# Value products in two row groups, idle products between TensorE's waits, and the conditioner's second weight in 32 loads

## The chip, the cores and the metric

The kernel runs on the 8 cores of one Trainium2 chip. Each core computes its own 16 of the 128 sequences, all with the same weights, and no core talks to another. The time is that of the slowest core, in microseconds (us) on the device, as the median of several runs.

## The reference

A batch of 128 sequences of 64 tokens with 256 features, and one conditioning vector of 256 for each sequence. Two layers:

```python
# layer 0: a mixer of rank 8, whose factors are computed from the conditioning vector
h = gelu(layernorm(cond) @ W1 + b1)
a1, b1_, a2, b2_ = split(h @ W2 + b2, 4)          # W2 is 256 x 8192, 8.4 MB; each factor 256 x 8 per sequence
y = gelu((x @ a1) @ b1_)
x = ((y @ a2) @ b2_) + x
# layer 1: a transformer block with FiLM
h = rmsnorm(x) * (1 + scale1(cond)) + shift1(cond)
att = softmax((h @ q_w + q_b) @ (h @ k_w + k_b).T / 16) @ (h @ v_w + v_b)
x = x + att @ proj_w + proj_b
h = rmsnorm(x) * (1 + scale2(cond)) + shift2(cond)
x = x + gelu(h @ mlp_w1 + mlp_b1) @ mlp_w2 + mlp_b2
```

## The kernel before, in words

Each core holds its tokens transposed (features on the partitions) in NCH = 4 chunks of 256 tokens, that is 4 sequences each, and KT = 2 tiles of 128 features. Every engine runs a list of steps written out by hand; the order of the calls is the order in which that engine works, and semaphores join the lists. All loads are issued by SyncE into one queue, in this order: the conditioner's head, the second conditioner weight `cond_w` (L347, 16 loads of 512 KB with 4 KB for each partition, in four quarters m with x after the first), the first film weight, qk, v and proj, and then, once the first factor is done, mlp_w1, the second film weight (L355) and mlp_w2.

TensorE's list (from L1026): `factor(m, k, odd)` (L873) makes the rank factors as the parts of `cond_w` land; between them stand `a_transpose`, `to_rank`, `order_b`, `from_rank` (L886, L899, L908, L916), which apply them to x twice. `film_products` (L929) and `film_transpose` make scale and shift. `score_weights` and `value_weights` (L834) fold q_w with k_w, and v_w with proj_w; `bias_products` (L857) and `bias_transpose` fold the biases. Per chunk: `mean_square` (L942) sums the squares over the partitions, `keys` (L949), `values` (L965), `score_products` (L975, two sequences at a time in two column groups), `probs_transpose` (L983, 64x64 blocks), `attend` (L990). A matmul in the source is two records in the trace for 32-bit operands.

`attend(c)` multiplies 128 tokens, two sequences, at once: `pt_sb` holds their transposed probabilities on the diagonal of a 128x128 block whose other two quarters were cleared by GpSimd (L396). `attended(c)` (L701) adds the result to x on VectorE. Between the engines a chunk of a norm goes: ScalarE `square` (L448), VectorE `square_sum` (L649), TensorE `mean_square`, ScalarE `inv_rms` (Ln and Exp, L454 and L457), VectorE `norm_film` (L655 and L658, with the product of GpSimd's `gain`, L392). The softmax goes: VectorE `row_max` (L680 to L686), ScalarE `exp_scores` (L473), VectorE `normalize` (L690, L692), TensorE `probs_transpose`, ScalarE `probs_evacuate` (L484), TensorE `attend`. In between, `high` (ScalarE) and `low` (VectorE) split the MLP's weights in two parts of reduced precision, and `high_h2` and `low_h2` its input. The MLP is then `up(n)` (to ps_q) and `down(n)` (to ps_c), 16 tiles of three products each (L800 to L802).

## Time and profile before

| | us |
|---|---|
| median of 3 runs | 127.69 (127.67 to 127.78) |
| the profiled execution | 128.06 |
| its span on the slowest core (core 5) | 126.3 |
| spans of the other cores | 121.7 to 125.6 |
| TensorE busy on core 5 | 109.0 |
| VectorE, ScalarE, GpSimd busy | 57.3, 57.9, 11.9 |
| moved from and to memory by a core | 15.15 MB |

[...]

```profile
PE   0498679789979949999999759999999999999990
DVE  1620011000115855968657697193884328333452
ACT  4520000025613457597776878699994222223200
PEclk9999999999999996899999995999999999999999
DMA  1898999999999940000000000000000004000004
```

The first 45 us are filled with transfers; TensorE is full from 47 us on but for one place near 73 us. [...] The length of a record of TensorE tells its clock too: eight records of `factor` take 0.64 us at full clock and 1.08 at half.

### The profile page before, as it was taken

The numbers are of one execution on the slowest core, as the hardware profiler recorded it, in microseconds if no ns is written. First come the engines' busy times: TensorE is split into PE (matmuls) and PEld (weight loads), VectorE is DVE, ScalarE is ACT, GpSimd is POOL, SyncE is SP. The second block draws the span as 40 slices with busy tenths as digits, with TensorE's granted clock in tenths as the row PEclk, the third lists the DMA queues.
The fourth block names the chain that finished last, engine by engine and source line by source line (L and its number), as shares of the span: only waits on it lengthen the run. The fifth ranks groups of instructions, "written<-read, shape, count | busy, mean of one in ns | idle before, by whom it ended". The sixth has DMA issues, their size and how long they took to land.

```text
span 126.3 us, 1855 instructions; the slowest of 8 cores (121.7 to 126.3 us)
## 1 busy us (share of the span) xinstructions
PE 109.0 (86%) x686; PEld 77.6 (61%) x686; DVE 57.3 (45%) x135; ACT 57.9 (46%) x124; POOL 11.9 (9%) x26
## 2 busy tenths in 40 slices
PE   0498679789979949999999759999999999999990
PEld 0473133134427718877788448888888888888860
DVE  1620011000115855968657697193884328333452
ACT  4520000025613457597776878699994222223200
POOL 6000000000030940000007003300000000000000
PEclk9999999999999996899999995999999999999999
DMA  1898999999999940000000000000000004000004
GB/s 39 203 298 275 343 354 319 341 359 357 315 352 340 344 191 13 3 5 3 0 0 0 5 0 0 0 0 0 0 0 0 5 0 166 0 0 0 3 0 166
DMA packets 4088, 15.15 MB, mean 120 GB/s; under 512 B 472, under 2 KB 488, under 8 KB 3696
## 3 DMA queue, kind: packets, MB, share of 16 engines
q1 hardware_dynamic: 4080, 15.04, 36.0%
q8 instruction: 5, 0.08, 0.3%
q14 instruction: 3, 0.02, 0.1%
HBM read 13.99 MB, written 1.05 MB: 119 GB/s over the span
## 4 chain that ended last, share of the span: by engine, by line
PE 57%; DMA 30%; SPq 5%; DVE 4%; issue 1%; ACT 0%
DMA film_raw<-film 17%; DMA stream<-cond_w 13%; PE ps_c L949 7%; PE ps_q L801 6%; PE ps_q L800 6%; PE ps_q L802 6%; PE ps_q L965 6%; PE ps_c L802 6%; PE ps_c L801 6%; PE ps_c L800 6%; PE ps_c L990 3%; SPq L347 3%; PE ps_c L942 2%; PE ps_c L975 2%; DVE gz L720 1%
## 5 line engine op out<-in xcount | busy, mean ns | idle before, releaser
L503 ACT ACTIVATE x_sb<-ps_q,head_sb 128x512 f32<-128x512 f32 x16 | 11.1, 695 | 17.0 <-PE ps_q L802 17.0
L873 PE MATMUL ps_q<-stream,hid 128*32 128x256 f32 x128 | 13.9, 550 | 2.5 <-DMA stream<-cond_w 2.4
L800 PE MATMUL ps_q<-h_hi,w_hi 128*128 128x512 f32 x32 | 13.0, 407 | 0.0
L711 DVE TENSOR_TENSOR gelu_lo<-x_sb,gelu_hi 128x512 fp32r<-128x512 f32 x16 | 11.0, 691 | 4.3 <-ACT x_sb L503 3.1
L801 PE MATMUL ps_q<-h_hi,w_lo 128*128 128x512 f32 x32 | 12.7, 397 | 0.0
L802 PE MATMUL ps_q<-h_lo,w_hi 128*128 128x512 f32 x32 | 12.6, 393 | 0.0
L801 PE MATMUL ps_c<-gelu_hi,w_lo 128*128 128x512 f32 x32 | 12.5, 389 | 0.0
L802 PE MATMUL ps_c<-gelu_lo,w_hi 128*128 128x512 f32 x32 | 12.5, 389 | 0.0
L800 PE MATMUL ps_c<-gelu_hi,w_hi 128*128 128x512 f32 x32 | 12.4, 389 | 0.0
L392 POOL TENSOR_TENSOR stream<-stream,film_sb 128x512 f32<-128x512 f32 x8 | 8.7, 1103 | 33.5 <-DVE stream L701 30.2
L873 PEld LDWEIGHTS ps_q<-stream,hid 128*32 128x32 f32 x128 | 3.7, 135 | 10.8 <-DMA stream<-cond_w 6.9
L614 DVE COPY a_sb<-ps_c 128x256 f32<-128x256 f32 x2 | 0.8, 425 | 20.4 <-PE ps_c L886 20.4
L949 PE MATMUL ps_c<-stream,g_sb 128*128 128x256 f32 x32 | 9.1, 436 | 0.0
L965 PE MATMUL ps_q<-vp_sb,stream 128*128 128x257 f32 x32 | 7.8, 386 | 0.0
L949 PEld LDWEIGHTS ps_c<-stream,g_sb 128*128 128x128 f32 x32 | 6.7, 215 | 1.1
L708 DVE CAST gelu_hi<-x_sb 128x512 fp32r<-128x512 f32 x8 | 3.4, 426 | 8.8 <-ACT x_sb L503 8.8
L800 PEld LDWEIGHTS ps_q<-h_hi,w_hi 128*128 128x128 f32 x32 | 6.3, 196 | 1.3
L802 PEld LDWEIGHTS ps_q<-h_lo,w_hi 128*128 128x128 f32 x32 | 6.1, 192 | 1.3
L801 PEld LDWEIGHTS ps_q<-h_hi,w_lo 128*128 128x128 f32 x32 | 6.2, 192 | 1.2
L801 PEld LDWEIGHTS ps_c<-gelu_hi,w_lo 128*128 128x128 f32 x32 | 6.0, 188 | 1.3
L800 PEld LDWEIGHTS ps_c<-gelu_hi,w_hi 128*128 128x128 f32 x32 | 6.0, 188 | 1.3
L802 PEld LDWEIGHTS ps_c<-gelu_lo,w_hi 128*128 128x128 f32 x32 | 6.0, 188 | 1.2
(122 smaller groups left out, 172.1 us busy)
## 6 DMA issues: line engine op xcount, KB each, us to landing
stream<-cond_w SPq DMA_DIRECT2D x16, 512.0 KB, 17.1
stream<-mlp_w SPq DMA_DIRECT2D x2, 1024.0 KB, 22.2
x_sb<-x_t SPq DMA_DIRECT2D x1, 1024.0 KB, 13.1
film_raw<-film SPq DMA_DIRECT2D x2, 512.0 KB, 19.9
out_t<-gz SPq DMA_DIRECT2D x4, 256.0 KB, 2.1
qk_sb<-qk_t SPq DMA_DIRECT2D x1, 512.0 KB, 19.1
vp_in_sb<-v_t_proj SPq DMA_DIRECT2D x1, 512.0 KB, 19.3
head_sb<-cond_head SPq DMA_DIRECT2D x1, 306.0 KB, 3.3
```

The costliest lines, as they stand in the source:

```text
L347: sp.dma_start(w2c_sb(m)[:, k, odd], w2c_d[m, k, odd]).then_inc(w2c_in[m][k][odd], 16)
L392: pool.tensor_tensor(per_seq(to), per_seq(x1[c]), of_film(f, 0, c), ALU.mult).then_inc(gain_done[f], 1)
L503: act.activation(gelu_f[:, n % UR, :], u_slot[n % UR][:, :], ACT.Gelu, bias=cols["mlp_b1"][:, j:j + 1]).then_inc(gelu_done, 1)
L708: dve.tensor_copy(gelu_hi[:, n % UR, :], gelu_f[:, n % UR, :]).then_inc(gelu_hi_done, 1)
L711: dve.tensor_tensor(gelu_lo[:, n % UR, :], gelu_f[:, n % UR, :], f32(gelu_hi[:, n % UR, :]), ALU.subtract).then_inc(gelu_lo_done, 1)
L800: pe.matmul(outp, w_hi, r_hi, start=start, stop=False)
L801: pe.matmul(outp, w_lo, r_hi, start=False, stop=False)
L802: return pe.matmul(outp, w_hi, r_lo, start=False, stop=stop)
L873: last = pe.matmul(factor_ps[m][32 * g:32 * g + 32, :], hid[:, k, odd, :], w2c_sb(m)[:, k, odd, g, :], start=False, stop=ends)
L949: last = pe.matmul(half(ps_c[c], e), g_sb[:, k, e * P:(e + 1) * P], h1[c][:, k, :], start=(k == 0), stop=(k == KT - 1))
L965: last = pe.matmul(v_ps[c][j], h1[c][:, k, j * P:(j + 1) * P], vp_sb[:, k, :], start=(k == 0), stop=(k == KT - 1))
L990: last = pe.matmul(ps_c[c][:, d * C + j * P:d * C + (j + 1) * P], v_sb[c][:, j, d * P:(d + 1) * P], pt_sb[c][:, j, :], start=True, stop=True)
```

## The change

- `attend(p)` works on a pair of chunks. Each sequence has its own product: 64 tokens of the contraction, in one of two row groups of the array, 64 columns, and the two sequences of a product go to two banks, ps_c of the pair. It waits for both chunks' probabilities. `pt_sb` holds them without zeros, so GpSimd's clearing is gone, and `probs_evacuate` is one instruction. `attended` reads the two banks through one pattern and is four instructions a chunk instead of two, after the whole pair.
- `keep_busy(n)` makes n products of ones with the identity, 128 columns, into a part of ps_q[0] that nothing reads; 21 of them stand among the factors, five ahead of `probs_transpose(3)` and one behind it.
- `cond_w` comes in 32 loads of 256 KB with 2 KB for each partition; a `factor` waits for both of its loads.
- The order changes around the first keys: on TensorE `mean_square(0, 0)` ahead of `value_weights`, and `keys(0)` and `mean_square(0, 1)` ahead of the second film products; on ScalarE `inv_rms(0, 0)` ahead of `square(0, 1)`; on VectorE `norm_film(0, 0)` ahead of `square_sum(0, 1)` and `bias_evacuate`, and `low(1, 1)` behind `attended(3)`.

```diff
-    w2c_d = dram("cond_w2", [4, KT, 2, P, R // 2, D])
+    w2c_d = dram("cond_w2", [4, KT, 2, 2, P, R // 4, D])
...
-        ps_c = [ctx.enter_context(nc.psum_tensor(f"ps_c{c}", [P, BANK], F32)) for c in range(NCH)]
+        ps_chunks = ctx.enter_context(nc.psum_tensor("ps_c", [P, NCH, BANK], F32))
+        ps_c = [ps_chunks[:, c, :] for c in range(NCH)]
...
+        def attended_ps(c, k, j):
+            at = (c % PC) * C + k * P + j * T
+            return ps_chunks[:, PC * (c // PC):PC * (c // PC + 1), at:at + T]
...
-                        sp.dma_start(w2c_sb(m)[:, k, odd], w2c_d[m, k, odd]).then_inc(w2c_in[m][k][odd], 16)
+                        for h in range(2):
+                            sp.dma_start(w2c_sb(m)[:, k, odd, h * R // 4:(h + 1) * R // 4],
+                                         w2c_d[m, k, odd, h]).then_inc(w2c_in[m][k][odd], 16)
...
-            pool.wait_ge(factor_mm, 4)
-            for c in range(NCH):
-                pool.memset(pt_sb[c][:, :, :], 0.0).then_inc(pt_cleared, 1)
...
             def probs_evacuate(c):
                 act.wait_ge(pt_turned, c + 1)
-                act.wait_ge(pt_cleared, NCH)
-                for w in SEQS:
-                    act.activation(pt_sb[c][w, :, w], ps_c[c][w, 0:TT * T].rearrange("p (j q) -> p j q", j=TT),
-                                   ACT.Copy).then_inc(pt_out, 1)
+                act.activation(flat(pt_sb[c]), ps_c[c][:, 0:TT * T], ACT.Copy).then_inc(pt_out, 1)
...
             g_evacuate()
+            inv_rms(0, 0)
             square(0, 1)
-            inv_rms(0, 0)
             vp_evacuate()
...
             def attended(c):
-                dve.wait_ge(att_mm, c + 1)
+                dve.wait_ge(att_mm, PC * (c // PC + 1))
...
                 for k in range(KT):
-                    dve.scalar_tensor_tensor(x1[c][:, k, :], half(ps_c[c], k), att_bias[:, k:k + 1],
-                                             x1[c][:, k, :], ALU.add, ALU.add).then_inc(x2_done, 1)
+                    for j in range(TT):
+                        x1_j = x1[c][:, k, j * P:(j + 1) * P].rearrange("p (w q) -> p w q", q=T)
+                        dve.scalar_tensor_tensor(x1_j, attended_ps(c, k, j), att_bias[:, k:k + 1], x1_j, ALU.add,
+                                                 ALU.add).then_inc(x2_done, 1)
...
             mixed(3)
+            norm_film(0, 0)
             square_sum(0, 1)
             bias_evacuate()
-            norm_film(0, 0)
+            square_sum(0, 2)
+            bias_vectors()
             film_evacuate(1)
-            bias_vectors()
-            square_sum(0, 2)
             low(0, 0)
...
             low_h2(0)
-            low(1, 1)
             low_h2(1)
             attended(2)
             attended(3)
+            low(1, 1)
...
-                pe.wait_ge(w2c_in[m][k][odd], 16)
+                pe.wait_ge(w2c_in[m][k][odd], 32)
...
-            def attend(c):
-                pe.wait_ge(pt_out, len(SEQS) * (c + 1))
-                for d in range(KT):
-                    for j in range(TT):
-                        last = pe.matmul(ps_c[c][:, d * C + j * P:d * C + (j + 1) * P], v_sb[c][:, j, d * P:(d + 1) * P],
-                                         pt_sb[c][:, j, :], start=True, stop=True)
-                last.then_inc(att_mm, 1)
+            def attend(p):
+                pe.wait_ge(pt_out, PC * (p + 1))
+                for i in range(PC):
+                    for d in range(KT):
+                        for j in range(TT):
+                            for n, w in enumerate(SEQS):
+                                c = PC * p + i
+                                at = i * C + d * P + j * T
+                                last = pe.matmul(ps_c[PC * p + n][:, at:at + T], v_sb[c][w, j, d * P:(d + 1) * P],
+                                                 pt_sb[c][w, j, :], start=True, stop=True)
+                    last.then_inc(att_mm, 1)
...
+            def keep_busy(n, ps=ps_q[0]):
+                for _ in range(n):
+                    pe.matmul(ps[:, 0:P], ones_f[:, :], ident[:, :], start=True, stop=True)
...
                     factor(0, k, odd)
+            pe.wait_ge(const_done, 1)
+            keep_busy(2)
             a_transpose(0)
+            keep_busy(2)
             to_rank(0)
...
                     factor(1, k, odd)
+                    keep_busy(2)
             order_b(0)
+            keep_busy(1)
             factor(2, 0, 0)
             from_rank(0)
             factor(2, 0, 1)
+            keep_busy(2)
             factor(2, 1, 0)
             factor_open(3)
+            keep_busy(1)
             factor(2, 1, 1)
+            keep_busy(2)
...
             factor(3, 1, 0)
+            keep_busy(1)
             factor(3, 1, 1)
+            keep_busy(2)
             order_b(1)
...
             score_weights()
+            mean_square(0, 0)
             value_weights()
-            mean_square(0, 0)
             bias_products()
+            keys(0)
+            mean_square(0, 1)
+            bias_transpose()
             film_products(1)
-            bias_transpose()
-            mean_square(0, 1)
-            keys(0)
             mean_square(0, 2)
+            values(0)
             film_transpose(1)
-            values(0)
             keys(1)
...
             attend(0)
-            attend(1)
...
             mean_square(1, 1)
+            keep_busy(5)
             probs_transpose(3)
-            attend(2)
-            attend(3)
+            keep_busy(1)
+            attend(1)
```

## Rows read from the trace of the kernel before

**Rows 1.** Spans of the cores and their mean granted clock.

```profile
core 0: 125.1 us, clock 0.932
...
core 3: 125.6 us, clock 0.959
...
core 5: 126.3 us, clock 0.973
```

**Rows 2.** Chain that ended last, core 5: start us, us, engine, tile, line, records.

```profile
25.77 20.94 DMA film_raw<-film
...
48.17 3.19 PE ps_c L949 x8
...
53.86 1.73 PE ps_c L949 x8
...
61.11 0.38 PE ps_c L983 x8
...
63.80 0.62 PE ps_c L975 x16
...
64.42 1.98 PE ps_c L990 x16
...
70.96 0.30 DVE peak L680
...
75.40 0.27 ACT stream L484
...
76.02 2.07 PE ps_c L990 x8
```

**Rows 3.** TensorE on core 5, in order of time.

```profile
36.14 0.64 PE L873 MATMUL ps_q<-stream,hid 128*32 128x256 f32 x8 [0.43 <-DMA stream<-cond_w]
...
38.49 1.15 PE L916 MATMUL ps_c<-y_sb,b_sb 32*128 32x256 f32 x16
...
43.31 0.59 PE L942 MATMUL ps_c<-row,ones_f 128*128 128x256 f32 x2
...
47.55 0.62 PE L942 MATMUL ps_c<-row,ones_f 128*128 128x256 f32 x2
...
73.43 0.45 PE L983 MATMUL ps_c<-ident,stream 64*64 64x64 f32 x8 [1.51 <-DVE stream L692]
```

**Rows 4.** Windows of core 3 (us, busy, PEclk, DMA), then TensorE on core 0.

```profile
36.00:40.00 4.00, 3.50 (x34) 1.88 (x36) 0.29 (x1) 0.77 (x2) 1.07 (x4) 0.59 1.02 358
...
35.91 0.64 PE L873 MATMUL ps_q<-stream,hid 128*32 128x256 f32 x8 [1.25 <-DMA stream<-cond_w]
...
50.92 1.89 PE L949 MATMUL ps_c<-stream,g_sb 128*128 128x256 f32 x8
```

**Rows 5.** VectorE on core 5: square_sum, ends of the first two norm_film.

```profile
41.09 0.43 DVE L649 TENSOR_TENSOR row<-sq 128x256 f32<-128x256 f32 x1
...
46.18 0.69 DVE L658 TENSOR_TENSOR stream<-stream,film_sb 128x512 f32<-128x512 f32 x1
...
51.01 0.69 DVE L658 TENSOR_TENSOR stream<-stream,film_sb 128x512 f32<-128x512 f32 x1
```

**Rows 6.** Core 5: weight loads of the first attend pair; attended.

```profile
64.34 1.86 PEld L990 LDWEIGHTS ps_c<-stream 128*128 128x128 f32 x16
...
76.44 0.87 DVE L701 SCALAR_TENSOR_TENSOR stream<-ps_c,att_bias,stream 128x256 f32<-128x256 f32 x2
```

**Rows 7.** Transfers: two stretches of core 5, and SyncE's issues of cond_w.

```profile
10.00:44.00 34.00, 29.30 (x243) 12.92 (x246) 6.14 (x16) 7.45 (x15) 3.83 (x7) 1.00 0.99 338
...
124.00:125.00 1.00, 0.00 (x0) 0.00 (x0) 0.00 (x0) 0.00 (x0) 0.00 (x0) 1.00 0.97 369
...
L347 SPq DMA_DIRECT2D stream<-cond_w x16: 347/664/3169, 2.2 to 17.2; - x16
```

**Rows 8.** First record of up(0), on core 3 and on core 0.

```profile
77.64 0.50 PE L800 MATMUL ps_q<-h_hi,w_hi 128*128 128x512 f32 x1
...
74.96 0.77 PE L800 MATMUL ps_q<-h_hi,w_hi 128*128 128x512 f32 x1
```

More of the change, by code:

```diff
@@ L101, in build_program @@
         s_sb = [later(3, NCH * TT * VC + c * TT * T, TT, T) for c in range(NCH)]
-        pt_sb = [later(3, NCH * TT * (VC + T) + c * TT * P, TT, P) for c in range(NCH)]
+        pt_sb = [later(3, NCH * TT * (VC + T) + c * TT * T, TT, T) for c in range(NCH)]
         cond_sb = sb("cond_sb", [B, D])
@@ L249, in build_program @@
         fused_step = sem("fused_step")
-        pt_cleared = sem("pt_cleared")
         film_mm = [sem(f"film{f}_mm") for f in range(2)]
@@ L388, in gain @@
                 else:
-                    pool.wait_ge(x2_done, KT * (c + 1))
+                    pool.wait_ge(x2_done, KT * TT * (c + 1))
                 pool.wait_ge(film_done[f], 2 * KT)
@@ L444, in square @@
                 else:
-                    act.wait_ge(x2_done, KT * (c + 1))
+                    act.wait_ge(x2_done, KT * TT * (c + 1))
                 if c >= 2:
@@ L1132 @@
     shared = {
-        "cond_w2": np.ascontiguousarray(np.asarray(L0_cond_W2).reshape(KT, P, 4, D, R // 2, 2).transpose(2, 0, 5, 1, 4, 3)),
+        "cond_w2": np.ascontiguousarray(np.asarray(L0_cond_W2).reshape(KT, P, 4, D, 2, R // 4, 2).transpose(2, 0, 6, 4, 1, 5, 3)),
         "qk_t": np.ascontiguousarray(np.stack([by_partition(np.asarray(w).T) for w in (L1_cond_q_w, L1_cond_k_w)], axis=1)),
```

## Prediction

> **What bounds the kernel now.** I read the spans of all cores first, since the time is that of the slowest [rows 1]; then the chain that ended last on core 5, the slowest [rows 2]. Up to 46.7 us it is a transfer, the second film weight (25.77 + 20.94); from there to 70.9 us TensorE without a gap; from 70.96 to 76 us a chain of VectorE and ScalarE; then TensorE to the end. The MLP from `up(0)` on is dense: on core 3 `up(0)` starts at 77.64 and the span ends at 125.6, 47.96 us later [rows 1, 8]. The change doesn't touch that part, so all is decided by when `up(0)` starts and by TensorE's clock there.
>
> Ahead of `up(0)`, three places lose time. [...] A core with the full clock there, core 0, starts its second `keys` 15.0 us after its last factor products (35.91 to 50.92) [rows 4]; core 5 takes 17.7 (36.14 to 53.86) [rows 2, 3]. (3) In the tail TensorE idles 1.51 us before the fourth `probs_transpose` [rows 3], and the last `attend` then takes 2.07 us for eight records, where the first pair took 1.98 for sixteen [rows 2]: half clock again. It goes on into the MLP: on core 0 `up(0)` starts at 74.96 and the span ends at 125.1, 50.1 us later, 2.2 more than on core 3 [rows 1, 8].
>
> **The sum, on core 5.** The anchor is its last factor product at 36.14 [rows 3], which a transfer sets: transfers run at 338 GB/s with a busy share of 0.99 from 10 to 44 us [rows 7].
>
> *Reordered front.* `mean_square(0, 0)` moves ahead of `value_weights`. Its input is done at 41.52 (41.09 + 0.43) [rows 5] and TensorE is free by then: 41.6 instead of 43.31 [rows 3]. From there `norm_film(0, 0)` ended 3.56 us later, at 46.87 [rows 5]; `square(0, 1)`, `square_sum(0, 1)` and `bias_evacuate`, which stood within that, now stand behind it, but VectorE still has `mixed(3)` first, so I take 3.5: `keys(0)` starts at 45.1 instead of 48.17. The bias products, moved ahead of it, fill TensorE up to about 45. It runs 1.73 us, to 46.8. The film products want a weight that lands at 46.7 [rows 2] and now stand behind `keys(0)`, `mean_square(0, 1)` and the bias transposes: that wait is gone. What is late next is `norm_film(0, 1)`: it ended 4.15 us after `mean_square(0, 1)` began (47.55 to 51.70) [rows 3, 5], with `high(0, 0)` and `low(0, 0)` still ahead of it, as they remain. So `keys(1)` starts at 46.8 + 4.15 = 51.0, and TensorE's own work ahead of it (film products, `mean_square(0, 2)`, `values(0)`) is shorter. Before it was 53.86: **2.9 us** earlier. Against core 0 as a check: 14.8 us behind the anchor, there 15.0. So the order brings next to nothing to an undisturbed core; it takes the wait and the slow clock from the late ones.
>
> *Idle products, front.* 21 products of 128 columns, two records each. Sixteen `attend` records of 128 columns took 1.98 us [rows 2], 0.124 each, so the 42 take 5 us at full clock and 10 at half, in the 28 us ahead of the anchor. They stand where TensorE waits for `cond_w` or, the last two, for ScalarE's copy of the factors ahead of `order_b(1)`. I cost them at nothing. What they cost with that cover gone: what does not fit, up to 10 less 5 at a clock that never rises. [...]
>
> *Row groups.* A pair of chunks goes from 16 records of 128x128 weights and 128 columns to 32 records of 64x128 weights and 64 columns, two row groups into two banks. Nearest rows: `score_products`, 0.62 us for 16, 39 ns each; `probs_transpose`, two row groups with 64 columns, 0.38 for 8, 47 ns [rows 2]; `from_rank`, four row groups with 128 columns of weights, 1.15 for 16, 72 ns [rows 3]. So 1.25 to 2.3 us a pair; I take 47 ns as the nearest in rows and columns, 1.5 us: **0.5** less for the first pair. `attend(0)` now waits for both evacuations; the second is over before TensorE gets there, since `score_products(2)` lies between. `attended` becomes eight instructions instead of four on VectorE. Even if each kept its 0.44 us [rows 6], 3.5 for the pair, `square_sum(1, 0)` and `normalize(2)` behind it would be done by about 67.4, and `row_max(3)` has its scores only at 67.6 (below): nothing, with little to spare.
>
> *Tail.* `keys(1)` to the first `attend` was 10.56 us (53.86 to 64.42) [rows 2]: 61.55. Plus 1.5, plus 4.56 of keys, values and scores (66.40 to 70.96): 67.6. The chain `row_max(3)`, `norm_film(1, 0)`, `normalize(3)`, `norm_film(1, 1)`, `high_h2(1)` was 70.96 to 75.40 [rows 2]: 72.05. `probs_evacuate(3)` is one instruction instead of two of 0.27 [rows 2], so `attend(1)` starts 0.35 behind it, not 0.62: 72.4. The whole second pair now runs there, where half of it once ran in the wait: 1.5 us, to 73.9. `low(1, 1)` moves behind `attended`, so `low_h2(1)` is not late. Plus 47.96: 121.9 us with the clock kept.
>
> *Clock in the tail.* Five idle products, 1.2 us by the same row, fill most of the 1.51 us. But behind `probs_transpose(3)` there is now one product and then some 1.6 us of nothing, where `attend(2)` was. I expect the slowest of eight cores still to lose the clock for a while. Between nothing and 3.6 (`attend(1)` at half, 1.4 more, and 2.2 as on core 0); I take **1.3**, about one short stretch. Span 123.2, 3.1 under 126.3. The profiled execution took 128.06, 1.76 around its span; the median of the runs is 127.69, and the 3.1 us go off that: **124.6 us**.
>
> *Transfers.* `cond_w` goes from 16 loads with 4 KB rows to 32 with 2 KB rows. An issue takes SyncE 0.35 us at least, 0.66 in the median and up to 3.17 where the queue is full [rows 7]; 16 more are 6 to 10 us of SyncE ahead of the film, qk, v and mlp loads, whose order stays, and delay nothing while the queue holds work, as its fullness shows. The only row of 2 KB rows is the store at the end, 369 GB/s at a share of 0.97 against 338 at 0.99 [rows 7]. Cost 0, between -0.8 and +2.
>
> **The rivals.**
> *The clock is kept in the tail*: the 1.3 stay in, 123.3 us. For: the longest wait is filled. Against: a new gap of 1.6 us.
> *Half the gain*: one core of eight still falls to half clock in the front, or the records of `attend` cost 72 ns (0.8 a pair more): 126.2 us. For: one core is enough.
> *Weight loads one behind another* (slower): `attend` has twice the weight loads, each of 128 columns. Today 16 of them take 1.86 us, 116 ns [rows 6]. If 32 stood in series, a pair would take 3.7 us, 2.2 more than I take, twice: 124.6 + 4.4, 129.0 us; it decides from 95 ns a load. Against it stands `from_rank`, 72 ns with 128 columns of weights. [...]
> *Small rows* (slower): `cond_w` is 8.4 MB, 24.8 us at 338 GB/s, all ahead of the anchor. At 303 GB/s, 2.9 us more, the gain is gone; at 290 it is 128.8 us. Against: the stores of 2 KB rows. [...]
>
> **How the numbers follow.** Forecast 0.47, clock kept 0.20, half the gain 0.18, no change within 0.2% (about what a measurement of this kernel can tell) 0.03, weight loads in series 0.05, small rows 0.07. Faster 0.85, same 0.03, slower 0.12. The range, 122.8 to 126.8, takes in the clock kept with 39 ns a record (0.5 under 123.3) and half the gain with a dearer tail; the slower cases are left out.
>
> **What would show it.** The anchor near 36 us on every core; `keys(0)` 9 us and `keys(1)` 15 us behind it on all of them; no film wait; 32 `attend` records in 1.5 us at full clock; `attend(1)` 4.8 us behind the last scores. It would be wrong by an anchor beyond 38 us, by over 2.2 us for a pair at full clock, by half clock ahead of `keys(1)`.

## The result, and the profile after

| | before | after |
|---|---|---|
| median of the runs, us | 127.73 | 131.52 |
| the profiled execution | 128.06 | 130.77 |
| span of its slowest core | 126.3 (core 5) | 129.0 (core 0) |

The changed kernel is slower: 1.027 of before, with an interval of 1.020 to 1.034. 124.6 us was forecast. (Ratios, here and below, leave disturbed runs out, so they needn't be the quotient of two medians.)

The spans and granted clocks of all cores, which answer to [rows 1]:

```profile
core 0: 129.0 us, clock 0.974
core 1: 126.3 us, clock 0.986
core 2: 128.0 us, clock 0.971
core 3: 127.4 us, clock 0.987
core 4: 127.5 us, clock 0.987
core 5: 128.9 us, clock 0.971
core 6: 125.6 us, clock 1.000
core 7: 125.3 us, clock 1.000
```

The clock is higher than before on six of the eight cores, and yet the span is longer on seven and the same on one: the clock alone doesn't explain that. The page of core 0, the granted TensorE clock in 40 slices of 3.2 us (a digit counts tenths of the full clock, 9 is 90% or more), and what DMA moved:

```profile
PEclk9999999999999999999999985699999999999999
DMA packets 6393, 15.17 MB, mean 118 GB/s; under 512 B 728, under 2 KB 744, under 8 KB 6000
```

The same line of the page of before:

```profile
DMA packets 4088, 15.15 MB, mean 120 GB/s; under 512 B 472, under 2 KB 488, under 8 KB 3696
```

The clock falls in one place, slices 24 to 26, which is 74 to 84 us. The same bytes went in 6393 pieces; before it was 4088.

The trace gives the clock as a share of the full one, and the length of a record goes with it. On core 0 of before, eight records of `factor`:

```profile
13.44 1.08 PE L873 MATMUL ps_q<-stream,hid 128*32 128x256 f32 x8 [0.47 <-DMA stream<-cond_w]
...
21.28 1.08 PE L873 MATMUL ps_q<-stream,hid 128*32 128x256 f32 x8 [0.29 <-DMA stream<-cond_w]
...
32.13 0.64 PE L873 MATMUL ps_q<-stream,hid 128*32 128x256 f32 x8 [0.52 <-DMA stream<-cond_w]
```

and the windows around them (the clock is the third number from the end):

```profile
13.00:15.00 2.00, 1.08 (x8) 0.20 (x8) 0.00 (x0) 0.38 (x1) 0.00 (x0) 1.00 0.92 295
21.00:23.00 2.00, 1.47 (x12) 0.41 (x16) 0.00 (x0) 0.00 (x0) 0.00 (x0) 0.50 1.01 313
32.00:33.00 1.00, 0.86 (x16) 0.55 (x20) 0.08 (x1) 0.25 (x1) 0.00 (x0) 1.00 1.00 291
```

At a share of 0.50 they take 1.08 us, at 1.00 0.64. At 13.44, ahead of the first fall that this trace shows (in the slice from 17 to 18 us), they take 1.08 as well, though the window says 1.00: so early, the length is to be read and not the share. In the changed kernel core 0 has 1.08 at 13.40 and 0.64 from 19.38 on.

The chain that ended last on core 0 (start, length, what), for [rows 2]:

```profile
38.12 0.64 PE ps_q L877 x8
...
64.46 1.93 PE ps_c L999 x32
...
71.14 0.30 DVE peak L682
...
74.20 0.70 DVE stream L660
74.93 0.63 ACT h_hi L483
75.78 3.25 PE ps_c L999 x32
```

And TensorE's timeline there (start, length, line, operation, and in brackets the idle time ahead and what ended it):

```profile
47.59 1.97 PE L953 MATMUL ps_c<-stream,g_sb 128*128 128x256 f32 x8 [0.63 <-DVE stream L660]
...
53.67 1.96 PE L953 MATMUL ps_c<-stream,g_sb 128*128 128x256 f32 x8 [0.46 <-DVE stream L660]
...
64.39 2.00 PE L999 MATMUL ps_c<-stream 64*128 64x64 f32 x32
...
71.94 1.28 PE L1038 MATMUL ps_q<-ident,ones_f 128*128 128x128 f32 x10
73.62 0.45 PE L987 MATMUL ps_c<-ident,stream 64*64 64x64 f32 x8 [0.40 <-DVE stream L694]
74.00 0.49 PE L1038 MATMUL ps_q<-ident,ones_f 128*128 128x128 f32 x2
75.78 3.25 PE L999 MATMUL ps_c<-stream 64*128 64x64 f32 x32 [1.29 <-ACT stream L487]
78.96 0.79 PE L804 MATMUL ps_q<-h_hi,w_hi 128*128 128x512 f32 x1
```

Slowest core against slowest core, by these starts (before, `up(0)` starts at 77.75 on core 5):

| stretch | before | after | change | forecast |
|---|---|---|---|---|
| start to the last factor products | 36.14 | 38.12 | +1.98 | 0 |
| from there to the first `attend` | 28.21 | 26.27 | -1.94 | -2.8 |
| from there to `up(0)` | 13.40 | 14.57 | +1.17 | -1.0 |
| `up(0)` to the end | 48.55 | 50.04 | +1.49 | -0.6 |
| clock, in the last two rows | | | | +1.3 |
| sum | 126.3 | 129.0 | +2.7 | -3.1 |

The last factor products start at 37.1 to 38.3 us on the eight cores; before it was 33.6 to 36.1. Three losses against one gain. The gain is in the front, as forecast but smaller. The first loss lies where the transfers set the pace; the other two lie around the last `attend`. I take them in turn.

### The profile page after: what moved, and what is told of

It reads as the page before. It is cut to its first block, busy times and chain, and to the rows that moved or that the text cites. A ratio compares the mean times of both kernels' runs of the same rounds, so it can differ in the third digit from the quotient of the medians.

```text
span 129.0 us, 2039 instructions; the slowest of 8 cores (125.3 to 129.0 us)
## 1 busy us (share of the span) xinstructions
PE 113.3 (88%) x772; PEld 84.4 (65%) x772; DVE 59.1 (46%) x143; ACT 56.6 (44%) x120; POOL 12.0 (9%) x22
## 2 busy tenths in 40 slices
DMA packets 6393, 15.17 MB, mean 118 GB/s; under 512 B 728, under 2 KB 744, under 8 KB 6000
## 3 DMA queue, kind: packets, MB, share of 16 engines
q1 hardware_dynamic: 6384, 15.05, 37.1%
## 4 chain that ended last, share of the span: by engine, by line
PE 56%; SPq 18%; DMA 10%; DVE 9%; issue 3%; ACT 2%; DVEq 0%
SPq L354 17%; DMA stream<-cond_w 10%; PE ps_q L804 6%; PE ps_q L805 6%; PE ps_q L806 6%; PE ps_c L953 6%; PE ps_c L805 5%; PE ps_c L804 5%; PE ps_c L806 5%; PE ps_q L969 4%; PE ps_c L999 4%; DVE stream L660 3%; DVE stream L657 2%; PE ps_c L979 2%; PE ps_c L946 2%
## 5 line engine op out<-in xcount | busy, mean ns | idle before, releaser
L400 POOL TENSOR_TENSOR stream<-stream,film_sb 128x512 f32<-128x512 f32 x8 | 9.9, 1249 | 70.0 <-DVE film_sb L637 40.3
L877 PE MATMUL ps_q<-stream,hid 128*32 128x256 f32 x128 | 11.5, 452 | 4.0 <-DMA stream<-cond_w 4.0
L804 PE MATMUL ps_q<-h_hi,w_hi 128*128 128x512 f32 x32 | 13.6, 426 | 0.0
L804 PE MATMUL ps_c<-gelu_hi,w_hi 128*128 128x512 f32 x32 | 12.4, 389 | 0.0
L1038 PEld LDWEIGHTS ps_q<-ident,ones_f 128*128 128x128 f32 x54 | 8.1, 210 | 4.6 <-issue 4.4
L1038 PE MATMUL ps_q<-ident,ones_f 128*128 128x128 f32 x54 | 10.4, 318 | 0.0
L953 PE MATMUL ps_c<-stream,g_sb 128*128 128x256 f32 x32 | 7.9, 390 | 1.1 <-DVE stream L660 1.1
L877 PEld LDWEIGHTS ps_q<-stream,hid 128*32 128x32 f32 x128 | 3.0, 119 | 8.6 <-DMA stream<-cond_w 7.0
L501 ACT ACTIVATE gelu_hi<-ps_q,head_sb 128x512 fp32r<-128x512 f32 x8 | 5.5, 690 | 4.9 <-PE ps_q L806 4.8
L436 ACT ACTIVATE b_rows<-ps_q 128x256 f32<-128x256 f32 x2 | 0.8, 384 | 15.5 <-PE ps_q L877 15.5
L953 PEld LDWEIGHTS ps_c<-stream,g_sb 128*128 128x128 f32 x32 | 5.7, 189 | 2.6 <-issue 1.9
## 6 DMA issues: line engine op xcount, KB each, us to landing
film_raw<-film SPq DMA_DIRECT2D x2, 512.0 KB, 15.6
vp_in_sb<-v_t_proj SPq DMA_DIRECT2D x1, 512.0 KB, 15.2
```

The source lines that it names most:

```text
L400: pool.tensor_tensor(per_seq(to), per_seq(x1[c]), of_film(f, 0, c), ALU.mult).then_inc(gain_done[f], 1)
L501: act.activation(gelu_hi[:, n % UR, :], u_slot[n % UR][:, :], ACT.Gelu, bias=cols["mlp_b1"][:, j:j + 1]).then_inc(gelu_hi_done, 1)
L804: pe.matmul(outp, w_hi, r_hi, start=start, stop=False)
L877: last = pe.matmul(factor_ps[m][32 * g:32 * g + 32, :], hid[:, k, odd, :], w2c_sb(m)[:, k, odd, g, :], start=False, stop=ends)
L953: last = pe.matmul(half(ps_c[c], e), g_sb[:, k, e * P:(e + 1) * P], h1[c][:, k, :], start=(k == 0), stop=(k == KT - 1))
L1038: pe.matmul(ps[:, 0:P], ones_f[:, :], ident[:, :], start=True, stop=True)
```

## Experiments

### The loads: rows, or their number?

Core 0 from 10 to 36 us (bounds and length, then busy time and records of PE, PEld, DVE, ACT, POOL, then the granted clock, the DMA share and GB/s), before:

```profile
10.00:36.00 26.00, 20.30 (x183) 7.11 (x186) 1.86 (x5) 4.88 (x9) 0.00 (x0) 0.80 0.99 335
```

and after:

```profile
10.00:36.00 26.00, 22.63 (x208) 11.90 (x207) 1.59 (x5) 4.89 (x9) 0.00 (x0) 1.00 1.00 314
```

The DMA engines are as full as before and move less. `cond_w`'s 8.4 MB take 26.7 us at 314 GB/s and 25.0 at 335: by this estimate 1.7 of the 2.0 us. Over all cores it is 333 to 341 before and 310 to 319 after, from 10 to 34 us. The first experiment does this part of the change alone:

```diff
-    w2c_d = dram("cond_w2", [4, KT, 2, P, R // 2, D])
+    w2c_d = dram("cond_w2", [4, KT, 2, 2, P, R // 4, D])
-                        sp.dma_start(w2c_sb(m)[:, k, odd], w2c_d[m, k, odd]).then_inc(w2c_in[m][k][odd], 16)
+                        for h in range(2):
+                            sp.dma_start(w2c_sb(m)[:, k, odd, h * R // 4:(h + 1) * R // 4],
+                                         w2c_d[m, k, odd, h]).then_inc(w2c_in[m][k][odd], 16)
```

> The kernel before with cond_w in 32 loads of 256 KB, 2 KB rows, and nothing else. Theory S (the small loads slow the transfers): in the changed kernel the last factor products start at 37.1 to 38.3 us on the eight cores, before at 33.9 to 36.1, and transfers run at 314 GB/s instead of 338. Then this kernel has its last factor products at 37 to 38.5 us too and takes about 2 us more than before, 129.5 to 130. Rival I (the idle products on TensorE or the new order slow the transfers or the factors, not the rows): last factor products at 34 to 36 us, 127.7 us as before.

129.22 us, 1.013 of before (1.010 to 1.017). The next has the old 16 loads, but each partition's 4 KB come from two places of 2 KB:

```diff
+                        sp.dma_start(w2c_sb(m)[:, k, odd].rearrange("p (h g) d -> p h g d", h=2),
+                                     w2c_d[m, k, odd].rearrange("h p g d -> p h g d")).then_inc(w2c_in[m][k][odd], 16)
```

> The kernel before with cond_w in 16 loads of 512 KB as before, but each partition's 4 KB lie in two pieces of 2 KB in memory. If the size of a row is the cause of slower transfers: as with 32 loads of 2 KB rows, about 129.5 to 130 us and last factor products at 37 to 38.5 us. If the number of loads is (SyncE's issues, or the end of each load): 127.7 us, last factor products at 34 to 36 us.

1.019 (1.014 to 1.023). Then 32 loads that keep rows of 4 KB, by taking 64 partitions each:

```diff
+                        for h in range(2):
+                            rows = slice(h * P // 2, (h + 1) * P // 2)
+                            sp.dma_start(w2c_sb(m)[rows, k, odd], w2c_d[m, k, odd, rows]).then_inc(w2c_in[m][k][odd], 16)
```

> The kernel before with cond_w in 32 loads of 256 KB, each 64 partitions by 4 KB: the number of loads of the change with the rows of before. If the size of a row is the cause: 127.7 us. If the number of loads is: 129.5 us or more. A side effect to be watched: half the partitions may be served by half of the DMA engines, which would show as a lower share and rate.

1.087 (1.080 to 1.094), a miss of the design: halving the partitions costs far more than what was to be measured. One last, in the other direction: 8 loads of 1 MB, with 8 KB for each partition.

```diff
-                    for odd in range(2):
-                        sp.dma_start(w2c_sb(m)[:, k, odd], w2c_d[m, k, odd]).then_inc(w2c_in[m][k][odd], 16)
+                    sp.dma_start(w2c_sb(m)[:, k], w2c_d[m, k]).then_inc(w2c_in[m][k][0], 16)
```

> The kernel before with cond_w in 8 loads of 1 MB with 8 KB for each partition. 2 KB rows ran at 311 to 322 GB/s from 10 to 36 us in 32 loads as in 16, 4 KB rows at 324 to 336. Theory S (fewer bytes behind each other in a row of a transfer lower the rate): if a piece of a transfer may be 8 KB, 330 to 345 GB/s and a time 0.99 to 1.0 of before; if the transfers cut it into 4 KB pieces, the packet count and the rate stay as before, 1.0, or a little slower, since a factor's data come in coarser steps. Rival (the position of the data in memory decides, not the length of a piece): the rate changes with an unchanged packet count.

0.997 (0.992 to 1.002). Core 0 from 10 to 34 us, in the order of the experiments (2 KB; 16 loads of 2 KB; 64 partitions; 8 KB):

```profile
10.00:34.00 24.00, 20.31 (x163) 7.21 (x167) 1.43 (x4) 4.88 (x9) 0.00 (x0) 1.00 1.01 314
```

```profile
10.00:34.00 24.00, 18.41 (x148) 6.14 (x147) 1.09 (x4) 4.88 (x9) 0.00 (x0) 0.94 1.01 318
```

```profile
10.00:34.00 24.00, 17.28 (x127) 5.46 (x127) 1.01 (x3) 2.61 (x7) 0.00 (x0) 0.64 1.03 259
```

```profile
10.00:34.00 24.00, 20.58 (x156) 7.81 (x156) 1.33 (x4) 4.44 (x9) 0.00 (x0) 1.00 1.00 332
```

Over all cores: 314 to 322, 315 to 324, 244 to 272, 330 to 336 GB/s; kernels with the old loads ran at 321 to 341, so the ranges touch, and on the chip of the 2 KB runs it was 322 to 332. It is the length of the contiguous piece, 2 KB against 4, and not the number of loads or SyncE's time to issue them; from 4 KB to 8 no gain can be told from none. Why a shorter piece costs the engines more isn't shown.

With 64 partitions the rate fell and the share did not (259 GB/s at 1.03 above), so the lower share that was to be watched for did not come. The size of a load made no difference here by itself: loads of 256 KB and of 512 KB are alike with 2 KB pieces (1.013 and 1.019, at 314 to 322 and 315 to 324 GB/s), and the 1 MB loads gained nothing that can be told from no change.

### What a pair of `attend` costs

The row groups alone, in the kernel before (the change's `attend`, `attended`, `probs_evacuate` and `pt_sb`):

```diff
-            attend(1)
...
-            attend(2)
-            attend(3)
+            attend(1)
```

> The kernel before with attend, attended, probs_evacuate and the clearing as in the changed kernel, nothing else. Theory R (a pair of 32 records takes the same 1.95 us at full clock as 16 whole ones, and the whole second pair now stands behind the last evacuation): from the first attend to up(0) 13.3 us at full clock, 14.6 with half clock, against 12.6 and 13.4 before; the time 0.8 to 1.5 us more than before, 128.2 to 129. Rival (what is lost in the tail comes from the idle products there): 12.6 to 13.4 us, time 127 to 127.5.

1.013 (1.004 to 1.023). A pair takes 2.00 us at full clock by the timeline and 3.68 at half. To tell what binds it, the next two change only the products. One has twice the moving columns:

```diff
-                                last = pe.matmul(ps_c[PC * p + n][:, at:at + T], v_sb[c][w, j, d * P:(d + 1) * P],
-                                                 pt_sb[c][w, j, :], start=True, stop=True)
+                                last = pe.matmul(ps_c[PC * p + n][:, at:at + P], v_sb[c][w, j, d * P:(d + 1) * P],
+                                                 flat(pt_sb[c])[w, :], start=True, stop=True)
```

> Measures what limits a record of the new attend. The kernel with the row groups alone, but each product of attend takes both of a chunk's 64 columns, 128 instead of 64, and writes 128 (the attention's result is then not the reference's). 32 records took 1.93 us, 60 ns each, at full clock. Theory L (the weight loads of 128 columns, one behind another, are the limit, and the products of the two row groups do overlap): still 60 to 65 ns a record. Theory M (the two row groups do not overlap, a record costs its moving columns): about twice, 110 to 120 ns, 3.5 us and more for a pair.

and one half the columns of weights:

```diff
-                                last = pe.matmul(ps_c[PC * p + n][:, at:at + T], v_sb[c][w, j, d * P:(d + 1) * P],
+                                last = pe.matmul(ps_c[PC * p + n][0:T, at:at + T], v_sb[c][w, j, d * P:d * P + T],
```

> The kernel with the row groups alone, but each product of attend has 64 columns of weights instead of 128 and so makes only the first half of its features (the others are left out). Theory L: a record falls from 60 to 30 to 47 ns, a pair from 1.93 to 1.0 to 1.5 us, at full clock. Theory M: 60 ns as before.

TensorE's timeline on core 0, 128 moving columns:

```profile
62.53 2.06 PE L997 MATMUL ps_c<-stream 64*128 64x128 f32 x32
```

and 64 columns of weights:

```profile
63.99 1.15 PE L997 MATMUL ps_c<-stream 64*64 64x64 f32 x32
```

Twice the moving columns change nothing (2.06 against 2.00); half the weight columns take it from 2.00 to 1.15. So the loads of the weights set the time, by their columns. How they stand to each other is seen in TensorE's weight loads (PEld) in the first 0.31 us of the first `attend`: in the kernel before (core 5), in the changed one (core 0), and with 64 columns of weights (core 0):

```profile
64.34 0.41 PEld L990 LDWEIGHTS ps_c<-stream 128*128 128x128 f32 x3
```

```profile
64.39 0.41 PEld L999 LDWEIGHTS ps_c<-stream 64*128 64x128 f32 x6
```

```profile
63.99 0.43 PEld L997 LDWEIGHTS ps_c<-stream 64*64 64x64 f32 x12
```

In the same 0.31 us three loads start where each takes all 128 rows, and six where each takes 64. By their single starts the six are three pairs: 7 ns within a pair, 0.11 us from pair to pair, the same 0.11 us as from one whole load to the next in the kernel before. The trace doesn't name row groups, but the `attend` of before, which has none, has no pairs. So within one row group a load of 128 columns waits 0.11 us for the one ahead of it, and the two row groups load side by side. With 64 columns the pairs follow at 0.06 us, and at half clock, in the last `attend` of the changed kernel, the pairs of 128 columns at 0.21. Thirty-two loads in two rows of 16 take as long as the 16 of before: 1.93 us now and 1.98 then, by the chains. That is 60 ns for each record, but no load takes 60 ns.

In these runs the time of a load goes by its columns and not by its rows: loads of 64 rows follow at the same 0.11 us as those of 128 (though there 128 moving columns might set it as well), and halving the columns nearly halves it, to 0.06.

### What the order and the idle products are worth

The changed kernel with its `cond_w` in 16 loads of 4 KB rows again:

```diff
-                        for h in range(2):
-                            sp.dma_start(w2c_sb(m)[:, k, odd, h * R // 4:(h + 1) * R // 4],
-                                         w2c_d[m, k, odd, h]).then_inc(w2c_in[m][k][odd], 16)
+                        sp.dma_start(w2c_sb(m)[:, k, odd], w2c_d[m, k, odd]).then_inc(w2c_in[m][k][odd], 16)
```

> The changed kernel with cond_w in 16 loads of 4 KB rows again. Theory S: the last factor products come 2 us earlier, at 34 to 36 us, and with them the end: 131.5 less 2 to 2.5, 129 to 129.5 us, that is still slower than before by 1%, since the pair of attend behind the last evacuation and the half clock in the tail remain. Rival I: no change from 131.5 us.

1.023 (1.020 to 1.026): most of the loss is not the loads'. The last factor products start at 35.8 to 39.2 us, in the median 0.9 earlier than in the changed kernel and not 2, and that with 4 KB pieces at 322 to 332 GB/s. The same with the old `attend(c)` in the old places, that is order and idle products alone:

```diff
-            attend(1)
+            attend(2)
+            attend(3)
```

> The changed kernel with attend and all that hangs on it, and the loads, as before: new order and idle products stay. If the row groups and the small rows are all that costs: 125 to 126.5 us, faster than before by 1 to 2%. If the idle products slow the transfers (theory P), about 127 us.

0.987 (0.979 to 0.995). The row groups, with the whole second pair behind the last evacuation, take 3.6% from a kernel that is 1.3% faster than before (on two chips). The order alone:

```diff
+            mean_square(0, 0)
             value_weights()
-            mean_square(0, 0)
             bias_products()
+            keys(0)
+            mean_square(0, 1)
+            bias_transpose()
             film_products(1)
-            bias_transpose()
-            mean_square(0, 1)
-            keys(0)
```

> The kernel before with the new order of the first keys on all three engines, nothing else. In the changed kernel the second keys starts 15.55 us behind the last factor products on six of eight cores, where the undisturbed cores of before have 14.96. Theory O (the order costs an undisturbed core 0.6 us, since the second norm_film now follows the first keys, and saves the late ones 2): on this kernel the distance is 15.5 on undisturbed cores, and none is at 17.6 for the film weight; the time 126.5 to 127.5. Rival: the 0.6 comes from the idle products or the small loads, the distance is 14.8 as I had predicted, and the time is 125.5.

1.001 (0.995 to 1.008). `keys(1)` starts 15.55 to 15.6 us behind the last factor products on six cores; before it was 14.96 to 15.2 on four, 16.1 on one and about 17.6 on three. The film wait is gone, and 0.6 us more stands on the undisturbed cores; the two others have 16.5 and 16.6.

A source of the 0.6 can be read in the traces. The second instruction of `norm_film(0, 0)` on VectorE and GpSimd's `gain` for the third chunk, in the changed kernel (core 0):

```profile
46.03 1.42 DVE L660 TENSOR_TENSOR stream<-stream,film_sb 128x512 f32<-128x512 f32 x1
```

```profile
45.35 1.55 POOL L400 TENSOR_TENSOR stream<-stream,film_sb 128x512 f32<-128x512 f32 x1
```

and GpSimd's four `gain` in the kernel before (core 5):

```profile
41.24 4.36 POOL L392 TENSOR_TENSOR stream<-stream,film_sb 128x512 f32<-128x512 f32 x4 [3.29 <-DVE film_sb L635]
```

In the old order GpSimd is done at 45.60, and VectorE's instruction, from 46.18 on, takes 0.69 us [rows 5]. In the new order it starts while GpSimd works, and takes 1.42; GpSimd's last two take 1.55 and 1.49, where they took 1.22 and 1.04. TensorE waits 0.63 us for it ahead of the first keys (the first line of its timeline above). In the eight kernels with `norm_film(0, 0)` moved ahead it is 1.41 to 1.42 on all 64 cores, in the twelve others 0.69 on all 96. That the two engines hinder each other, and that this is the 0.6, is a reading of these lines; no run moves one of them by itself.

The idle products of the front alone, then those of the tail alone:

```diff
+            pe.wait_ge(const_done, 1)
+            keep_busy(2)
             a_transpose(0)
+            keep_busy(2)
             to_rank(0)
```

> The kernel before with the 21 idle products among the factors, nothing else. With 4 KB rows put back, the changed kernel still had its last factor products at 35.8 to 39.2 us and transfers at 322 to 332 GB/s, against 33.6 to 36.1 and 333 to 341 before. Theory P (the idle products slow the transfers or hold TensorE up): here too the rate is 322 to 332 and the last factor products come about 1 us late; the granted clock is full from 34 to 48 us on all cores; the time 127 to 128. Rival Q (that was the row groups' or the chip's spread): rate 333 to 341, anchor 34 to 36 us, full clock in the front, and all second keys 15 us behind it; the time 125.5 to 126.5.

```diff
+            keep_busy(5)
             probs_transpose(3)
+            keep_busy(1)
```

> The kernel before with the five idle products ahead of probs_transpose(3) and the one behind it, nothing else. Idle products in the front alone gave 1.001 of before, in front and tail 0.989. Theory T (the gain is the clock kept in the tail, 0.9 us from the first attend to up(0) and 0.5 to 2 us behind it): 0.987 to 0.992 here too, clock 1.00 from 66 to 92 us on all cores, distance from the first attend to up(0) 12.6 us. Rival (front and tail are needed together, since a core that is late in the front sets the time): 0.995 to 1.0, with the clock kept in the tail.

The front ones: 1.001 (0.996 to 1.005); `keys(1)` is 14.96 to 15.5 behind on all cores, with no 17.6 among them, but the tail then loses the clock on six of eight, where before did on all. Nor do they slow the transfers by anything that can be told: 323 to 333 GB/s and last factor products at 35.6 to 38.0 us, where the two kernels without them on the same chip (order alone, row groups alone) had 326 to 333 and 35.4 to 37.6. The tail ones: 0.992 (0.987 to 0.997), with the clock at 1.00 from 66 to 92 us on all eight cores and 12.6 us from the first `attend` to `up(0)`. Both together, in the old order, with the change's place for `low(1, 1)`:

```diff
             attended(3)
+            low(1, 1)
...
                    factor(1, k, odd)
+                    keep_busy(2)
...
+            keep_busy(5)
             probs_transpose(3)
+            keep_busy(1)
```

> The kernel before with the idle products in the front and in the tail, low(1, 1) behind attended, and the old order of the first keys; attend and the loads as before. Order and idle products together gave 0.987 of before with the second keys 15.55 us behind the last factor products, in the old order it was 14.96 where the clock was kept. If the order costs 0.6 us once the clock is kept: 0.982 to 0.985, about 125.7 us. Rival (the order is still needed for the film weight's wait): 0.987 to 0.99.

0.989 (0.985 to 0.993), which can't be told from the tail ones alone: nothing here shows that those in the front are worth anything. And a new order around the first keys, with `mean_square(0, 1)` ahead of them:

```diff
+            mean_square(0, 1)
             bias_products()
...
+            keys(0)
             film_products(1)
             bias_transpose()
-            mean_square(0, 1)
-            keys(0)
```

> A version meant to beat both: idle products in front and tail, attend and loads as before, and an order between the two: mean_square(0, 1) stands ahead of keys(0), not behind it, and norm_film(0, 1) ahead of low(0, 0). In the changed order the second norm_film began only after the first keys (mean_square(0, 1), inv_rms, high, low, norm_film, 4.2 us), which set the second keys 15.55 us behind the last factor products. If that chain was the cause: here 14.1 to 14.5 us, against 14.96 in the old order, and 0.98 to 0.985 of before. Rival (the transfers of qk and of the film weight set the first keys on most cores anyway): 0.987 to 0.989, as the two versions before it.

A miss: 0.998 (0.994 to 1.002), 15.6 to 16.7 us behind. The first keys wait on VectorE (core 3). `norm_film(0, 0)` begins 7.55 us behind the last factor products and takes 2.9, both its instructions beside GpSimd's; in the changed kernel (core 0) it began at 7.18 and took 2.14. What was won behind the first keys was lost ahead of them:

```profile
47.51 1.96 PE L949 MATMUL ps_c<-stream,g_sb 128*128 128x256 f32 x8 [1.30 <-DVE stream L658]
```

### What makes the wait ahead of the last `attend`

With the old `attend` and the idle products, `attend(2)` fills the wait for the last probabilities (order and idle products alone, core 3):

```profile
73.69 1.16 PE L997 MATMUL ps_c<-stream 128*128 128x128 f32 x8
75.49 1.16 PE L997 MATMUL ps_c<-stream 128*128 128x128 f32 x8 [0.64 <-ACT stream L491]
76.41 0.48 PE L807 MATMUL ps_q<-h_hi,w_hi 128*128 128x512 f32 x1
```

With the pair TensorE has nothing left for 1.29 us. So first the pair was split. The last chunk's turned probabilities go to ps_q[1], which leaves ps_c free, and the first half of `attend(1)` waits only for three chunks (4 KB rows):

```diff
+        turned_probs = ps_c[0:NCH - 1] + [ps_q[1]]
...
-                pe.wait_ge(pt_out, PC * (p + 1))
                 for i in range(PC):
+                    pe.wait_ge(pt_out, PC * p + (i + 1 if p else PC))
```

> The changed kernel with cond_w in 4 KB rows, and the last chunk's turned probabilities in another bank, so that attend(1) does its first half as soon as the third chunk's are out, in TensorE's wait, and only its second half behind the last evacuation. Theory W (what costs in the tail is that the whole pair stands behind the last evacuation and leaves a wait that lets the clock fall): the distance from the first attend to up(0) falls from 13.3 to 14.9 us to 12.6, the granted clock from 66 to 92 us is 1.00, and the time falls from 1.023 of before to 0.985 to 0.99, about 126.3 us. Rival (the records of the row groups themselves lose the clock or cost): no more than 0.5 us less than the kernel with 4 KB rows, about 1.02 of before.

1.002 (0.997 to 1.008) where the pair in one piece had 1.023, and the clock is kept on all cores (core 0):

```profile
74.50 1.11 PE L1001 MATMUL ps_c<-stream 64*128 64x64 f32 x16
75.86 1.11 PE L1001 MATMUL ps_c<-stream 64*128 64x64 f32 x16 [0.26 <-ACT stream L487]
```

But why is the evacuation late at all? ScalarE's timeline in the changed kernel, core 0:

```profile
73.28 0.61 ACT L483 ACTIVATE h_hi<-stream 128x512 fp32r<-128x512 f32 x1
73.80 0.26 ACT L487 ACTIVATE stream<-ps_c 128x128 f32<-128x128 f32 x1
74.93 0.63 ACT L483 ACTIVATE h_hi<-stream 128x512 fp32r<-128x512 f32 x1 [0.87 <-DVE stream L660]
75.47 0.26 ACT L487 ACTIVATE stream<-ps_c 128x128 f32<-128x128 f32 x1
```

The probabilities are turned by 74.07 (73.62 + 0.45), and ScalarE is idle from 74.06 to 74.93. It waits for VectorE's `norm_film(1, 1)`, because `high_h2(1)` stands ahead of `probs_evacuate(3)` in its list. Nothing in the data asks for that. Three kernels have the two lines swapped: the changed one with 4 KB rows, the one before with all idle products, and the latter with the new order of the first keys and banks in one piece.

```diff
-            high_h2(1)
             probs_evacuate(3)
+            high_h2(1)
```

> The changed kernel with 4 KB rows (1.023 of before), and on ScalarE probs_evacuate(3) ahead of high_h2(1). In that kernel's trace (core 0) the last probabilities are turned by 72.0 us, ScalarE is idle from 72.05 to 72.92 because high_h2(1) waits for VectorE's norm_film(1, 1), and probs_evacuate(3) stands behind it, 73.45 to 73.7; attend(1) starts at 73.77. Theory E (the wait is made by the place in ScalarE's list): the evacuation runs at 72.1, attend(1) starts at 72.4 to 72.5, behind 0.1 us of wait or none, the clock is kept on all cores, a pair stays at 1.93 to 2.0 us, and from the first attend to up(0) it is 12.0 to 12.2 us where it was 13.3 at full clock; the MLP to the end of the span is 48.0 us, not 49.2 to 50.6. About 1.00 of before (0.995 to 1.005). Theory S (it is the whole pair behind the last evacuation that costs, and the clock falls for the little work in the products of half the rows): attend(1) starts earlier, but the clock still falls, 1.01 to 1.015.

> Before with the idle products in the front and the tail, the old order of the first keys (0.989 of before), and probs_evacuate(3) ahead of high_h2(1) on ScalarE. Theory E: the last attend starts right behind the third (no 0.64 us of wait), from the first attend to up(0) 11.9 to 12.0 us where it was 12.6; up(0) then waits for nothing, since h_lo of the second half is done about 1.0 us before the last attend ended in the kernel without this edit, so 0.6 us off: 0.983 to 0.986 of before. Theory U (up(0) has its second input only about then, or probs_evacuate(3) now delays high_h2(1)): within 0.2 us of the kernel without the edit, 0.987 to 0.990.

> As the kernel before it in this call, but with the changed kernel's order of the first keys (0.987 of before without the edit on ScalarE, on another chip). With the clock kept in both, the two tell what the order brings. Theory O (the order takes the late weight's wait off the slowest core): 0.3 to 0.7 us faster than the other, with keys(1) 15.55 us behind the last factor products on every core. Theory N (it only swaps one wait for another: 15.55 instead of 14.96 on an undisturbed core, and a wait for the qk weights on others): 0 to 0.6 us slower than the other.

0.985 (0.977 to 0.992), 0.982 (0.974 to 0.990) and 0.987 (0.977 to 0.997), on one chip. ScalarE and TensorE in the first of them, core 3:

```profile
72.65 0.58 ACT L485 ACTIVATE stream<-ps_c 128x128 f32<-128x128 f32 x2
73.78 0.63 ACT L481 ACTIVATE h_hi<-stream 128x512 fp32r<-128x512 f32 x1 [0.54 <-DVE stream L658]
```

```profile
73.28 2.00 PE L997 MATMUL ps_c<-stream 64*128 64x64 f32 x32
75.22 0.50 PE L802 MATMUL ps_q<-h_hi,w_hi 128*128 128x512 f32 x1
```

The 1.29 us of wait are gone, the clock stays at 1.00 from 66 to 92 us on all cores, and from the first `attend` to `up(0)` it is 12.0 us, where the kernel without the swap had 13.3 at best and up to 15.0. With the old `attend` it is 11.85. So the pair is next to no loss, once nothing stands in front of its evacuation: two lines take the changed kernel with 4 KB rows from 1.023 to 0.985, on two chips. The swap came out better than the 1.00 expected of it; some of that may be the chip, for the last factor products start at 34.4 to 37.4 us there and at 35.8 to 39.2 in the run without it. With the old `attend` and all idle products, where the clock was kept already, the trace gives the swap 0.7 us (12.6 to 11.85); the ratios (0.989 and 0.982) have intervals that overlap. The swap alone in the kernel before was not run.

What the order of the first keys is worth stays open. With the clock kept it read 0.987 against 0.982 here, and 0.987 against 0.989 on two chips before; the intervals overlap. The trace says 0.6 us for the old order on an undisturbed core (14.96 against 15.55). A place for `norm_film(0, 0)` ahead of the others but behind GpSimd's `gain` was not tried.

## Why the prediction was wrong

**The gain in the front** came, in part. Before, core 5's first `keys` behind the film wait took 3.19 us at a clock of 0.57 (48 to 52 us), and core 3 had 0.59 from 36 to 40 us [rows 4]. The film wait is gone on all cores, the clock is 1.00 on all of them from 34 to 48 us and no core is 17.6 us late. But `keys(1)` is 15.55 us behind the anchor, not 14.8 (by its own terms the forecast was 14.9). The step that failed is the end of `norm_film(0, 0)`, 3.5 us behind `mean_square(0, 0)`: the first keys started at 4.05 (43.54 to 47.59). The prediction moved what stood around it on VectorE and took the instruction's length from the old place; beside GpSimd's `gain` it took 1.42 us instead of 0.69. Less the 0.63 us that TensorE waited for it, `keys(1)` would stand at 14.9, by an estimate that no run tests. The next, 4.15 from `mean_square(0, 1)` to `keys(1)`, was 4.28 (49.39 to 53.67), and `mean_square(0, 0)` itself, forecast 5.5 us behind the anchor, was at 5.4. Two cores were later: core 5 (16.15) waited 0.52 us for the first film weight, and core 3 (16.49) 0.3 us for the qk weights, behind which both instructions of `norm_film(0, 0)` took 1.4 us. Other transfers took the place of the one that was no longer waited for. It shows most in the kernel with order and idle products alone, core 4:

```profile
41.34 1.99 PE L841 MATMUL ps_q<-qk_sb 128*128 128x256 f32 x8 [0.81 <-DMA qk_sb<-qk_t]
```

The argument "a stall goes, so what is late next" was made for the engines in their order, not for the queue of loads nor for engines that now work at the same time.

**"Cost 0, between -0.8 and +2"** for the transfers was the upper end: +1.98. Of that the small pieces explain the greater part, 1.7 us by the rate and 1.3% when they are the only change; other kernels with the old loads, on other chips, have their last factor products at 34.4 to 39.2 us, so the rest may be spread. The nearest row for a 2 KB piece was taken from the stores [rows 7], while what matters is a load with all eight cores reading. The rival of small rows had its threshold at 303 GB/s for giving back the whole gain; it ran at 310 to 319, which takes some two thirds of it. The row of stores has the same length of piece but the other direction, at a time when nothing is loaded; it should not have been an end of the range by itself.

**"I take 47 ns", 1.5 us a pair**: 60 ns a record, 1.93 us. The row taken, `probs_transpose`, has the two row groups and the moving columns of the new `attend`, but half its columns of weights, and by these the time goes: its eight loads take 0.31 us in the trace of before, pairs at 0.06 us as in the run with 64 columns of weights. The rival of weight loads in series had the price of a load right, for its 116 ns [rows 6] are the 0.11 us at which they follow each other. What it had wrong is which of them do: 16 in each row group, not all 32, for the two row groups load side by side. So a pair took 1.93 us and not 3.7, and the row groups by themselves won next to nothing (1.93 against 1.98). That this rival's 129.0 lies nearest to what was measured is luck. The row of `from_rank`, held against it, has four row groups and 256 moving columns; its loads start in fours, 0.21 us apart, which again speaks against a single series and says nothing of a load's price.

**The tail** was right in its start and wrong in its reading. `attend(1)` was to start 4.8 us behind the last scores; it does by 4.64 (71.14 to 75.78). That wait was taken as given because `high_h2(1)` is a link of the chain [rows 2]. It is a link by its place in the list, not by its data, and moving `attend(2)` out of the wait behind it was what cost.

**"Clock in the tail", 1.3**: on core 0 the last pair took 3.25 instead of 1.93, and the MLP 50.04 instead of 47.96, together 3.4 us. That is near the upper end of 3.6, and of all steps it missed by the most. Six idle products ahead of a wait of 1.29 us did not keep the clock on six of eight cores (0.87 to 0.93 from 66 to 92 us); the same six with the wait filled kept it on all (1.00). On cores 6 and 7, which kept it, `up(0)` to the end is 48.1 and 48.0 us, as forecast. From the first `attend` to `up(0)` they have 13.3 us, 0.9 over the 12.4 forecast at full clock, which is the two pairs.

Added up on the profiled executions, 129.0 against 123.2: 2.0 for the transfers, 0.9 for the front, 0.9 for the two pairs and 2.1 for the clock.

Of the measured shares: the small rows cost 1.3% alone, and between the changed kernel (1.027) and the same with 4 KB rows (1.023) it is 0.4%, on other chips. Whether these differ isn't settled.

## What to carry to other kernels

Before work is moved out of a wait, ask whether the wait has a reason: a link in the chain of waits may be only a place in an in-order list, and swapping two lines there was worth more than the whole change (1.023 to 0.985, on two chips). Cost a product with few moving columns by its weight loads: here their columns set the time (0.11 us for 128, 0.06 for 64), those of one row group followed one another, and those of two row groups ran side by side, so splitting 128 rows into two groups of 64 won next to nothing while the columns of weights stayed (1.93 us a pair against 1.98). When an instruction is moved, look at what the other engines do at its new time; its length may not move with it (1.42 us here, where it was 0.69). Keep the contiguous piece of a large load at 4 KB or more when all cores load at once (321 to 341 GB/s here, and 310 to 324 with 2 KB).

## What the runs showed of the hardware

- Pieces of 2 KB: 310 to 324 GB/s for a core with all eight loading; 4 KB 321 to 341; 8 KB 330 to 336.
- Loads of 64 partitions, in turn to the lower and the upper half: 244 to 272 GB/s, some 0.77 of the rate of 128, at a busy share of the DMA engines of 1.03 to 1.04. Why is not shown.
- Eight records of `factor` (32 columns of weights, 256 moving columns): 0.64 us where the granted clock is 1.00 and 1.08 where it is 0.50.
- Weight loads of 32-bit operands in `attend`, one behind another in a row group: 0.11 us from start to start for 128 columns and 0.06 for 64 at full clock, and 0.21 for 128 at half, with 64 rows as with 128. Loads of two row groups start 7 ns apart at full clock and run side by side.
- An instruction of VectorE with two inputs took 1.42 us instead of 0.69 at a place where GpSimd's products of the same size run, which took 1.55 and 1.49 instead of 1.22 and 1.04.
- Six idle products of 128 columns, 1.5 us of TensorE, kept the clock in the tail on all cores (1.00 from 66 to 92 us), where it fell on every core of before (0.87 to 0.93). That was worth 0.8% (0.992, 0.987 to 0.997).
